# Two convolutions and a block fit on eight cores: the half-precision phases put in one row, the fit spread over them

**Trace summary.** The page is one execution under the profiler, slowest core; times in us unless marked ns, Lnnn a source line. Parts: engine busy times, 40 slices in busy tenths (PEclk is TensorE's granted clock), DMA queues, the critical chain, the costliest instruction groups (busy, mean ns, idle before and its releaser), DMA issues.

```text
span 2095.0 us, 63527 instructions; the slowest of 8 cores (2081.7 to 2095.0 us)
## 1 busy us (share of the span) xinstructions
PE 1923.9 (92%) x28140; PEld 1077.4 (51%) x28140; DVE 1630.4 (78%) x1005; ACT 1351.7 (65%) x1316; POOL 1418.7 (68%) x887
## 2 busy tenths in 40 slices
PE   6998896786699999999999999999999999999996
PEld 4876342332247875433345886444445876444442
DVE  4554799989975678998885767888885667888886
ACT  4443574665585454876787543788888544788885
POOL 3221485776675666887786665888887565788885
PEclk8999997988899999999999999999999999999998
DMA  4579584556543687999982577766772577777771
GB/s 90 136 172 137 101 124 76 85 92 102 98 76 101 168 181 173 209 212 188 209 141 47 156 191 171 135 103 103 106 106 46 145 184 174 124 106 103 104 103 24
DMA packets 196042, 267.26 MB, mean 128 GB/s; under 512 B 29970, under 2 KB 154930, under 8 KB 195762
## 3 DMA queue, kind: packets, MB, share of 16 engines
q0 software_dynamic: 120384, 119.55, 40.0%
q1 hardware_dynamic: 74392, 143.50, 25.8%
q10 hardware_dynamic: 986, 0.08, 0.0%
HBM read 315.70 MB, written 57.17 MB: 178 GB/s over the span
## 4 chain that ended last, share of the span: by engine, by line
PE 63%; DVE 10%; issue 10%; POOL 8%; DMA 4%; SPq 2%; ACT 2%; POOLq 0%; ACTq 0%; DVEq 0%
PE P L978 26%; PE P L987 17%; PE P L948 6%; PE P L952 5%; PE P L950 5%; PE P L996 4%; POOL xl_a L716 3%; POOL ot_a L728 3%; DVE most_d_a L1281 3%; POOL early_a L747 2%; DVE most_x_a L1273 2%; DMA d_scratch<-diff_a 2%; DVE st_a L1104 2%; DMA xt_a<-in_x 2%; DMA h_a<-h_a 1%
## 5 line engine op out<-in xcount | busy, mean ns | idle before, releaser
L747 POOL TENSOR_TENSOR early_a<-y_a 128x1024 f16<-128x1024 f16 x448 | 855.2, 1910 | 282.0 <-ACT y_a L866 215.9
L978 PE MATMUL P<-h_a,w_a 64*64 64x512 f16 x5376 | 683.8, 386 | 81.5 <-ACT y_a L866 76.9
L978 PE MATMUL P<-x_a,w_a 64*64 64x512 f16 x5472 | 696.1, 386 | 9.3 <-issue 9.3
L860 ACT ACTIVATE h_a<-P,bias 128x1024 f16<-128x1024 f32 x400 | 445.2, 1113 | 276.1 <-PE P L987 273.4
L1281 DVE TENSOR_REDUCE most_d_a<-early_a 128x1 f32<-128x2048 f16 x224 | 511.4, 2283 | 113.9 <-POOL early_a L747 113.4
L1273 DVE TENSOR_REDUCE most_x_a<-x_a 128x1 f32<-128x2048 f16 x228 | 518.7, 2276 | 0.5
L866 ACT ACTIVATE y_a<-P,bias2w_a 128x1024 f16<-128x1024 f32 x448 | 498.8, 1113 | 15.3 <-POOL early_a L747 13.0
L978 PEld LDWEIGHTS P<-h_a,w_a 64*64 64x64 f16 x5376 | 265.6, 107 | 456.2 <-issue 286.3
L987 PE MATMUL P<-h_a,w_a 64*32 64x512 f16 x5376 | 462.4, 384 | 2.0 <-issue 2.0
L996 PE MATMUL P<-x_a,w_a 64*32 64x512 f16 x3584 | 438.7, 385 | 4.6 <-issue 4.6
L987 PE MATMUL P<-x_a,w_a 64*32 64x512 f16 x5424 | 381.9, 380 | 8.9 <-issue 6.0
(11 more groups left out here) (123 smaller groups left out, 2095.1 us busy)
## 6 DMA issues: line engine op xcount, KB each, us to landing
x_a<-in_x POOLq DMA_DIRECT2D x228, 512.0 KB, 6.4
out<-ot_a SPq DMA_DIRECT2D x80, 512.0 KB, 4.5
xt_a<-in_x SPq DMA_DIRECT2D x80, 384.0 KB, 4.8
rt_a<-rr_scratch SPq DMA_DIRECT2D x80, 192.0 KB, 3.7
xt_a<-in_x SPq DMA_DIRECT2D x160, 64.0 KB, 4.5
y_scratch<-yt_a SPq DMA_DIRECT2D x20, 512.0 KB, 4.9
ot_a<-y_scratch SPq DMA_DIRECT2D x20, 512.0 KB, 6.1
h_a<-h_a SPq DMA_DIRECT2D x72, 132.0 KB, 3.3
```

The costliest lines, as they stand in the source:

```text
L747: nc.gpsimd.tensor_tensor(out=d16[:, u.m % DC, :, :], in0=y[:, :, 1:W + 1], in1=y[:, :, 0:W], op=ALU.subtract).then_inc(bd_done, 1)
L860: nc.scalar.activation(to, z, ACT.Relu, bias=p.bias1[:, 2:3]).then_inc(bh_done, 1)
L978: mm = nc.tensor.matmul(P[to, :], w[rows, k, :], src[rows, k:k + W], start=k == 0, stop=False, skip_group_check=True)
```

**Starting point.**

| what | before |
|---|---|
| runs | 2096.26, 2158.29, 2299.68 us |
| profiled execution: time, span of its slowest core | 2097.25, 2095.0 us |
| granted TensorE clock, mean of a core | 0.966 to 0.972 |
| busy share: PE, DVE, ACT, POOL | 92, 78, 65, 68% |
| matmuls in all; exact ones (L948, L950, L952 and their like) | 28140; 2880 |
| first matmul of an exact step begins | 14.79 us |
| last matmul of the last sweep ends | 2076.11 us |
| x loads of the sweeps: count, size, queue's packets | 228, 512 KB, 120384 |

**Task.**

```python
# x (16, 16, 512, 512); w1, w2 (16, 16, 3, 3)
out = relu(conv3x3(x, w1) + b1)
x = conv3x3(out, w2) + b2 + x                      # layer 0
x_left = pad(x[..., :W - 1], left by 1)            # layer 1
xc = x - x_left
In_max = abs(xc).max()                             # over ALL 16 images
x1 = part_quant1(xc, In_max)                       # to a power-of-two step set by In_max
# 8x8 blocks of image 0: fit each channel to channels 0, 1 and a constant
base = inv(ATA) @ a_base
r1 = part_quant1(a_base^T @ (base @ d), In_max)
rr = where(loss <= 10, r1, d1); rr = where(flat, d1, rr)
return rr + x_left                                 # rr of image 0, added to every image
```

**Patch.**

- The order becomes exact 0, sweeps 0 to 3 in a row, exact 1 to 3 in a row.
- The fit's base part starts at the same step; its chunks come every 72 steps (16 before), with 6 steps between stages (1 before). The final adds of group 0 start 6 steps behind the last chunk, still one every 4 steps, and still among sweeps.
- The part of the bound that comes from the sweeps is reduced over partitions and worked out from step N - 16 on; behind the last exact step only the exact maximum is reduced and compared.
- The weights of the exact convolutions are laid out on the host, one load for each of the four sets, with no clearing ahead of it.
- `x16` and `h16` lose the 16-element pads between images. The matmuls of the outer taps cover 511 columns, and the middle tap comes first.

```diff
-MAIN = Plan([(g, EXACT, True) for g in range(GROUPS)], SWEEPS, base=HELD + LAG + 6, final=GROUP + HELD + LAG + 6)
+CHUNKS_END = HELD + LAG + 6 + BASE_LEAD + 3 * 72 + 66
+MAIN = Plan([(0, EXACT, True, True)] + [(g, SWEEPS, False, False) for g in range(GROUPS)]
+            + [(g, EXACT, True, True) for g in range(1, GROUPS)],
+            base=HELD + LAG + 6, final=CHUNKS_END + 6, stretch=6, spacing=72)
...
-        self.chunk_at = {chunk0 + k * 16: k for k in range(CHUNKS)}
+        self.stretch = stretch
+        self.chunk_at = {chunk0 + k * spacing: k for k in range(CHUNKS)}
...
-        x16 = sb("x16", [128, 16 + XG * 4 * PITCH], F16)
-        h16 = sb("h16", [128, HC, TW], F16)
+        x16 = sb("x16", [128, XG, 4, W], F16)
+        h16 = sb("h16", [128, HC, 2, W], F16)
...
-    def load_taps(eng, c, q, part=slice(None)):
...
-        for to, of in moves[part]:
-            eng.dma_start(to, of).then_inc(taps_in[c, q], 16)
+    def load_taps(eng, c, q):
+        eng.dma_start(taps(c, q), p.taps[:, c - 1, q]).then_inc(taps_in[c, q], 16)
...
     def chunk_at(t, ago):
-        return plan.chunk_at.get(t - ago)
+        return plan.chunk_at.get(t - ago * plan.stretch)
...
+        OUT = (slice(1, W), slice(0, W), slice(0, W - 1))
+        IN = (slice(0, W - 1), slice(0, W), slice(1, W))
...
-            mm = nc.tensor.matmul(P[to, :], w[rows, k, :], src[rows, k:k + W], start=k == 0, stop=False,
+            mm = nc.tensor.matmul(P[to, OUT[k]], w[rows, k, :], src[rows, IN[k]], start=k == 1, stop=False,
...
-            for k in range(3):
+            for k in (1, 0, 2):
...
+        def bound_all():
+            dve.wait_ge(y_max, len(plan.exact))
+            nc.vector.tensor_reduce(p.parts[:, 0:1], maxes[:, :], op=ALU.max, axis=AX.X, apply_absolute_value=True
+                                    ).then_inc(parts_set, 1)
+            dve.wait_ge(whole_set, 2)
...
+                if flag is None and t == N - 16:
+                    parts_others()
+                if flag is None and t == N - 12:
+                    bound_others()
```

More of the change, by code:

```diff
@@ L119, with __init__ @@
 class Plan:
-    def __init__(self, runs, sweeps, base, final):
+    def __init__(self, runs, base, final, stretch=1, spacing=16):
         self.steps, self.quads = [], []
-        for group, tiles, out in runs:
+        for group, tiles, exact, out in runs:
             for b in range(tiles):
+                if not exact:
+                    self.quads.append(Quad(len(self.quads), group, b, len(self.steps)))
                 for pair in (2 * group, 2 * group + 1):
[L127 to L131, removed]
+                    self.steps.append(Step(len(self.steps), pair, b, b == 0, b == tiles - 1, exact, out))
         self.N = len(self.steps)
@@ L157, in quad @@
         return self.quads[u.k // 2 + ahead]
-GROUP = HELD + 2 * SWEEPS
-MAIN = Plan([(g, EXACT, True) for g in range(GROUPS)], SWEEPS, base=HELD + LAG + 6, final=GROUP + HELD + LAG + 6)
+CHUNKS_END = HELD + LAG + 6 + BASE_LEAD + 3 * 72 + 66
+MAIN = Plan([(0, EXACT, True, True)] + [(g, SWEEPS, False, False) for g in range(GROUPS)]
+            + [(g, EXACT, True, True) for g in range(1, GROUPS)],
+            base=HELD + LAG + 6, final=CHUNKS_END + 6, stretch=6, spacing=72)
 SCAN0, SCANS = HELD, PAIRS * TILES
-AGAIN = Plan([(0, EXACT, True)] + [(g, TILES, False) for g in range(GROUPS)]
-             + [(GROUPS - 1, TILES, False)] + [(g, EXACT, True) for g in range(1, GROUPS)], 0,
+AGAIN = Plan([(0, EXACT, True, True)] + [(g, TILES, True, False) for g in range(GROUPS)]
+             + [(GROUPS - 1, TILES, True, False)] + [(g, EXACT, True, True) for g in range(1, GROUPS)],
              base=SCAN0 + SCANS + LAG + 9, final=SCAN0 + SCANS + 2 * TILES - 40)
@@ L209, in scales_of, with build @@
     link(nc.vector.tensor_tensor(out=lsb2, in0=lsb, in1=lsb, op=ALU.mult))
-def build(nc, x, w1, b1, w2, b2, wrows, brows, hmask, real, wlaid, blank, out):
+def build(nc, x, taps, b1, b2, wrows, brows, hmask, real, wlaid, blank, out):
     with ExitStack() as ctx:
@@ L215, in build @@
         p.x, p.out = x, out
-        p.w1, p.b1, p.w2, p.b2, p.wrows, p.brows = w1, b1, w2, b2, wrows, brows
+        p.taps, p.b1, p.b2, p.wrows, p.brows = taps, b1, b2, wrows, brows
         p.hmask_in, p.real_in = hmask, real
@@ L279, in runs @@
             run = [o]
-def tap_loads(q):
-    return len(list(runs(q)))
 def run_stage(p, tag, flag, plan):
@@ L392, in run_stage @@
         bsum = sb("bsum", [C, 2])
-        x16 = sb("x16", [128, 16 + XG * 4 * PITCH], F16)
-        h16 = sb("h16", [128, HC, TW], F16)
-        zero = h16[:, 0, 16:16 + W]
+        x16 = sb("x16", [128, XG, 4, W], F16)
+        h16 = sb("h16", [128, HC, 2, W], F16)
+        zero = h16[:, 0, 0, :]
         w16 = sb("w16", [128, LAID], F16)
@@ L407, in run_stage @@
         ev = sb("ev", [128, 12])
-        cleared = sem("taps_cleared")
         zeroed = sem("zeroed")
@@ L443, in taps @@
         return tapt[:, c - 1, q]
-    def load_taps(eng, c, q, part=slice(None)):
-        w = p.w1 if c == 1 else p.w2
-        moves = [(taps(c, q)[rows_in(c, q, r), :, place(q, o0) * C:place(q, o0) * C + (o1 - o0 + 1) * C],
-                  w[:, :, 1 - r + o0:2 - r + o1, :].rearrange("i k y o -> i k (y o)")) for r, o0, o1 in runs(q)]
-        for to, of in moves[part]:
-            eng.dma_start(to, of).then_inc(taps_in[c, q], 16)
+    def load_taps(eng, c, q):
+        eng.dma_start(taps(c, q), p.taps[:, c - 1, q]).then_inc(taps_in[c, q], 16)
     def data(t, slot):
@@ L458, in quad_x @@
     def quad_x(quad):
-        at = 16 + quad.n % XG * 4 * PITCH
-        return x16[:, at:at + 4 * PITCH].rearrange("p (i w) -> p i w", w=PITCH)[:, :, 0:W]
+        return x16[:, quad.n % XG, :, :]
     def held_in(u, i):
@@ L554, in load_result @@
                 sp.wait_ge(added, adds(plan.outs[u.o - RR]))
-            if flag is None and 2 * HELD <= u.o < 2 * HELD + RR:
+            if flag is None and HELD <= u.o < HELD + RR:
                 sp.wait_ge(f_done, HELD)
@@ L617, in load_final @@
             u, i = plan.outs[v], v % 2
-            if flag is None and v < 2:
-                sp.wait_ge(stored[i], 16 * stores_in(plan.outs[2 * HELD - 1], i))
             if v >= 2:
@@ L640, in _ @@
             if flag is None:
-                sp.wait_ge(cleared, 1)
-                load_taps(sp, 1, 0, slice(0, None, 2))
+                load_taps(sp, 1, 0)
             load_x(steps[1])
             if flag is None:
-                sp.wait_ge(cleared, 2)
-                load_taps(sp, 1, 1, slice(0, 4))
+                load_taps(sp, 1, 1)
             load_x(steps[2])
@@ L655, in _ @@
                 if flag is None and t < 2:
-                    sp.wait_ge(cleared, 3 + t)
                     load_taps(sp, 2, t)
@@ L724, in result @@
                 pool.wait_ge(stored[i], 16 * stores_in(plan.outs[u.o - OR], i))
-            if flag is None and 2 * HELD <= u.o < 2 * HELD + OR:
+            if flag is None and HELD <= u.o < HELD + OR:
                 pool.wait_ge(f_stored[i], HELD // 2 * 16)
@@ L748, in bounded_diff, with reduce_parts @@
                                     op=ALU.subtract).then_inc(bd_done, 1)
-        def reduce_parts():
-            pool.wait_ge(parts_set, 1)
+        def reduce_parts(n):
+            pool.wait_ge(parts_set, n)
             nc.gpsimd.partition_all_reduce(p.whole[:, :], p.parts[:, :], 128, bass.bass_isa.ReduceOp.max
@@ L770, in _ @@
             if flag is None:
[L771 to L774, removed]
                 nc.gpsimd.memset(y16[:, :, :, 0:1], 0.0).then_inc(edges, 1)
@@ L804, in _ @@
                 if flag is not None and t == SCANNED + LAG + 3:
-                    reduce_parts()
+                    reduce_parts(1)
+                if flag is None and t == N - 15:
+                    reduce_parts(1)
             if flag is None:
-                reduce_parts()
+                reduce_parts(2)
     @block.scalar
@@ L851, in bounded_relu @@
                 act.wait_ge(by_conv, 2 * ((plan.swept[old.k - 2] if old.last else old).m + 1))
-            z, to = bank(P1, u.s), data(h16, u.k % HC)
+            z, to = bank(P1, u.s), h16[:, u.k % HC, :, :]
             if u.b in BLANK:
@@ L872, in _ @@
                 act.dma_start(p.bias1[:, 2:3], of.broadcast_to([8, C])).then_inc(bias1_in, 16)
-                act.wait_ge(cleared, 1)
-                load_taps(act, 1, 0, slice(1, None, 2))
                 act.wait_ge(zeroed, 1)
@@ L883, in _ @@
             if flag is None:
-                act.wait_ge(cleared, 2)
-                load_taps(act, 1, 1, slice(4, None))
                 of = p.b2.rearrange("(c a) -> c a", a=1)
@@ L986, in tail @@
                 return
-            mm = nc.tensor.matmul(P[to, :], w[rows, k, :], src[rows, k:k + W], start=False, stop=k == 2,
+            mm = nc.tensor.matmul(P[to, OUT[k]], w[rows, k, :], src[rows, IN[k]], start=False, stop=k == 2,
                                   skip_group_check=True)
```

(43 more changed lines are left out.)

**Effect.** Run time went down by 3.6%.

The changed kernel takes 2026.22 us (median; 2018.15 to 2029.91), 0.9636 of the kernel before, 95% interval 0.9598 to 0.9674. That is faster by 3.6%, about half of the gain that was forecast, and 21 us above the range. The profiled execution took 2027.93 us, with a span of 2026.1 us on its slowest core and 2000.6 to 2026.1 us over the cores.

The account below looks back on a forecast made before the run. TensorE was taken to bound exact steps and undisturbed sweeps, VectorE sweep 0 with the fit. Terms: 2097 - 90 (fit) - 15 (x loads) - 25 (switches) - 10 (start, bound) = 1957 us; predicted 1955, range 1905 to 2005.

Parts of the forecast that it names:

- spreading the fit: Sweeps beside the block fit: same VectorE work, spread over some 300 steps, meets 90 us of slack; about 90 of 131 us back.
- three smaller terms: Beside the fit: x loads in longer pieces 15 us, six fewer switches about 25, lighter start and shorter bound perhaps 10.
- the mechanism: Sweep 0: VectorE, busy with the fit for about 122 us, bounds it; a sweep step leaves VectorE about 0.3 us.
- The fit's cost: Four windows of sweep 0: 5863 matmuls would take 269 us at sweep 2's rate, so the fit costs about 131 us.
- the 41 us: Sweeps beside the fit: the part of its 131 us forecast to stay after about 90 us came back.
- Lumps of the base part and the long stages: Fit on VectorE: these still come in lumps deeper than the few buffered steps, so only about 90 of 131 us return.
- The final adds: Sweep 1: they hold it to 1880 matmuls in 100 us, DMA engines at 0.98; some 35 us in all.
- longer pieces of the x loads: Sweep beside the final adds: x loads in longer pieces may return 15 of some 35 us.
- The shorter bound: Bound at the kernel's end: together with the lighter start, perhaps 10 us back.
- A lighter start: Start of the kernel: together with the shorter bound, perhaps 10 us back.
- Fewer switches: Between exact steps and sweeps: six fewer switches, each with four half-filled steps, give about 25 us.

**Why the prediction was wrong.**

It said that VectorE bounds the sweep where the block fit runs, that spreading the fit would give back about 90 of 131 us, and with 50 us from three smaller terms it came to 1957 us. The kernel takes 2026.22 us. The main cause was right: with the fit packed as before and all else changed, the kernel takes 2080.34 us, so the spreading is worth 54 us and is nearly all of the gain. So was the mechanism, on the whole: packed, ScalarE stands 67 us in front of results of the fit that VectorE has yet to give, and TensorE waits 75 us for the y that ScalarE has not put away; spread, 0 and 9 us. The sizes were not right.

- **The fit's cost was mis-sized, and that is the largest miss.** "The fit costs about 131 us" came from four windows of 100 us, all taken for sweep, whose first begins at 200 us. On the profiled core the last exact matmuls run until 228.4 us, 49 of them in that window, and the first check of x ends only at 222.8 us (median core). VectorE checks x once for every quad, two steps of a sweep, and an undisturbed quad takes 5.16 us. By these checks the first sweep takes 392.2 us for 56 quads, 103 more than undisturbed. What was forecast to stay, 41 us, was near: 42 us stay. So 61 us came back, not 90.
- **What stays is not what was named, so that the 41 us came near is luck.** Lumps of the base part and the long stages on VectorE were given as the reason for the rest. Without VectorE's arithmetic in the chunks the stretch under the fit still takes 861.0 us against 868.0, and the first 20 quads, which hold the base part, cost 7.7 us, where sweeps without any fit lose 7.3 and 4.7 us in theirs. Some of TensorE's remaining pauses lie close behind the chunks' loads and stores, some with no releaser; how the 42 us divide is left open.
- **The final adds gave back nothing.** They were priced at 35 us, of which longer pieces of the x loads were to return 15. The adds cost 26 us before and 31 after. With the pads put back, and so the short pieces of 1 KB, the kernel takes 2019.8 us, the same within the intervals. What held this part was partly VectorE's place in the queue: it stood 29 to 51 us in front of loads that hadn't landed (2 to 25 us in the kernel before). With the adds two steps later it stood 0 us on all cores but one, and the kernel took 2007.63 us.
- **The shorter bound lengthened the kernel.** A lighter start and a bound worked out in part ahead of the end were to give 10 us. The start gave 3. With the whole bound at the end the kernel took 2009.29 us, and its last phase was 8 us shorter: the early reduction takes GpSimd out of the exact steps for 14.7 us, and TensorE waits 8.2 to 10.3 us for it, while it shortens the tail behind the last exact maximum by 3 us. The Trainium skill, GPSIMD Engine Reference, section "Instruction dispatch", says that the first call of a freshly loaded GpSimd kernel pays about 6 us for loading its code; the trace agrees, with 6.03 us of idle time before the reduction.
- **Fewer switches gave more than forecast, and the end took some back.** 25 us were forecast, for six fewer switches; the order has seven changes between exact steps and sweeps before and two after, so five fewer. The three gaps of before, of 20 exact steps and a quad each, cost 179.6 - 20 x 8.39 - 5.16 = 7 us each beyond their work, 20 in all, and sweeps 2 and 3 lost 13 us that the last 23 quads no longer lose (they take 2 us less than undisturbed): 35 us. But the kernel now ends on exact steps with nothing beside them. From the last check to the end it takes 546.8 us, 17 more than 60 exact steps and the 26.0 us of before: 8 are the bound's place, and the other 9 were not broken down. On the profiled cores the last matmul now ends 38 us ahead of the kernel's end, and 19 before.

The terms, forecast and measured on the median core: fit 90 and 61, adds 15 and -5, switches 25 and 35, start, bound and end 10 and -15; 140 and 76 us. The slowest core, which sets the time, takes 7 us of this back: it ends 14 us behind the median core after, and 7 before.

A few rows show that end, behind the last matmul on the profiled core (1988 us). VectorE goes round in 4.7 us an exact step, three operations each:

```profile
1996.11 1.20 DVE L1240 TENSOR_REDUCE maxes_a<-diff_a 128x1 f32<-128x1024 f32 x1
1997.23 2.53 DVE L1235 TENSOR_TENSOR diff_a<-yt_a 128x1024 f32<-128x1024 f32 x1
1999.69 1.21 DVE L1225 TENSOR_TENSOR yt_a<-P,xt_a 128x1024 f32<-128x1024 f32 x1
2000.82 1.20 DVE L1240 TENSOR_REDUCE maxes_a<-diff_a 128x1 f32<-128x1024 f32 x1
```

**What to carry to other kernels.**

Work for an engine that has a little slack in each step should be laid out in time against that slack: the same fit cost the sweeps 103 us in one place and 42 when spread over nearly five times the steps (282 instead of 60). A chain that hands results from engine to engine wants that distance too: packed, ScalarE stood 67 us in front of VectorE's results, and its work for the sweep with it; spread, not at all. Price such a cost from marks inside the stage (one instruction per step of it), not from windows that may begin in the stage before. An engine that works in order should get its loads by more steps ahead than the landing time in that stage, and a rare operation of GpSimd belongs where nothing waits for that engine.

**What the runs showed of the hardware that was not expected.**

- A reduction over partitions that the profile shows at 0.40 us took GpSimd 14.7 us among ordinary adds: 6.03 us of idle time before it and 8.25 us behind it, ahead of the next ordinary operation.
- VectorE's subtraction of two operands in SBUF takes 1.22 us alone (1862.62 us in the changed kernel's timeline) and 2.46 to 2.53 us at the end of the kernel, beside GpSimd's adds of 2.3 to 2.4 us: each ends 1.1 us behind the end of an add that began before it. The Trainium skill, SBUF — State Buffer, section "SBUF: two separate sides", calls the ports that the two engines share an exclusive lock, held for a whole instruction; the doubled time agrees with that.
- Pieces four times as long (4 KB instead of 1 KB; 32832 packets instead of 120384 for the same 119.55 MB) cut the queue's time by 14%, 843 to 727 us of 16 engines, and the kernel's time not at all.
